# Attention over four layers: two-part float32r scores in the second layer, strip-wise score and max products in the last two, and a lent score tile

### What is the reference?

```python
# x: (16, 128, 32, 32), so n = 1024 positions; conv = 1x1 convolution, float32 throughout
# layer 0: 1 head of 128
h = silu(group_norm(x)); q, k, v = conv(h)
x = x + conv(softmax(q.T @ k / sqrt(128)) @ v)
# layer 1: 4 heads of 32
x = x * sigmoid(fc2(relu(fc1(mean(x))))) + x
q, k, v = conv(x); o = v @ softmax(q.T @ k / sqrt(32))   # per head
x = o * sigmoid(conv(o)) + o
# layers 2 and 3: 8 heads of 16 (layer 3 with a group norm ahead)
q, k, v = linear(x); x = x + linear(softmax(q @ k.T / 4) @ v)
```

### What does the change do?

Layer 1's queries and keys are split in two parts, a float32r part and the rest; the four products of parts make 4 x 32 = 128 contraction rows, and each 128x512 half of a score tile is one float32r matmul in place of two bfloat16 ones. The float32r rows share their memory with the bfloat16 rows of the later layers, so the rows of ones that the shift needs are written anew for layer 2. In layers 2 and 3 each score and max matmul of 128 output rows becomes four of 32 output rows, each in its own column strip of the array, with the same moving operand. In layer 1 the value products of the two halves are issued together. In turn 3, from tile 19 on (LONE_FROM), all scores go to one score tile and the two banks of the other are lent to the max tiles.

```diff
+WIDE_TERMS = [("h", "h"), ("h", "l"), ("l", "h"), ("l", "l")]
...
-L1_ROWS = len(TERMS) // 2 * DIM[1]
+L1_ROWS = len(WIDE_TERMS) * DIM[1]
...
+LONE_FROM = (2 * STEPS[1] - LATE_POINTS[1]) // 2 + 2
...
-        q_rows = pair("q_rows", [128, 8, N], BF16)
-        k_rows = pair("k_rows", [128, 8, N], BF16)
+        q_wide = pair("q_wide", [128, HEADS[1], N], F32R)
+        k_wide = pair("k_wide", [128, HEADS[1], N], F32R)
+        q_rows, k_rows = ([rows[:, :, :].bitcast(BF16).rearrange("p h (a n) -> p (h a) n", a=2) for rows in wide]
+                          for wide in (q_wide, k_wide))
...
-        qp = {part: sb(f"q_{part}", [C, N], BF16) for part in "hml"}
-        kp = {part: sb(f"k_{part}", [C, N], BF16) for part in "hml"}
+        q_high, k_high = sb("q_high", [C, N], F32R), sb("k_high", [C, N], F32R)
+        qp, kp = ({"h": high[:, 0:HALF].bitcast(BF16), "m": high[:, HALF:N].bitcast(BF16)} for high in (q_high, k_high))
+        qp["l"], kp["l"] = (sb(f"{n}_low", [C, N], BF16) for n in "qk")
+        ones = sb("ones", [2, 1, N], BF16)
...
+        def score_tile(turn, i):
+
+            return score_ps[0 if turn == CROWDED and i >= LONE_FROM else i % 2]
...
+        side += [score_ps[1][:, half] for half in HALVES]
         beside_at = {(0, n): tile for n, tile in zip(PROJECTED, [score_ps[0][:, HALVES[0]], score_ps[0][:, HALVES[1]],
-                                                                 score_ps[1][:, HALVES[0]], score_ps[1][:, HALVES[1]], *side])}
+                                                                 score_ps[1][:, HALVES[0]], score_ps[1][:, HALVES[1]], *side[0:2]])}
...
-            last_reader, free_at, reserved, clock = [None] * SIDE_BANKS, [0] * SIDE_BANKS, {0, 1}, [0]
+            last_reader, free_at, reserved, clock = [None] * len(side), [0] * len(side), {0, 1, 3, 4}, [0]
...
+            def strips(tile, left, right):
+
+                for strip in range(4):
+                    rows = slice(32 * strip, 32 * strip + 32)
+                    ins = pe.matmul(tile[rows, :], left[:, rows], right, start=True, stop=True, tile_position=(0, 32 * strip))
+                return ins
...
-                    pe.matmul(tile[:, :], q_rows[s][0:SPLIT, h, chunk(c)], k_rows[s][0:SPLIT, h, keys],
-                              start=True, stop=True).then_inc(S["max_tile"], 1)
+                    strips(tile, q_rows[s][0:SPLIT, h, chunk(c)], k_rows[s][0:SPLIT, h, keys]).then_inc(S["max_tile"], 1)
...
+            def lend_tile():
+
+                for i in (3, 4):
+                    reserved.remove(i)
+                    last_reader[i], free_at[i] = ("rows_max_ready", row_tiles_done[0] - 1), clock[0]
+
+            def call_in_tile():
+
+                for i in (3, 4):
+                    reserved.add(i)
+                    name, n = last_reader[i]
+                    pe.wait_ge(S[name], t[name].value(n))
+
+            def scores(s, layer, i, before, halves=(0, 1), first=None, alone=False):
...
-                        pe.wait_ge(S["rows_max_ready"], t["rows_max_ready"].value(row_tiles_done[0] - 1))
+                        pe.wait_ge(S["rows_max_ready"], t["rows_max_ready"].value(row_tiles_done[0] - (0 if alone else 1)))
...
-                tile = score_ps[n % 2]
+                tile = score_ps[0 if alone else n % 2]
...
-                        keys = HALVES[j]
-                        for a in (h, 4 + h):
-                            ins = pe.matmul(tile[:, keys], q_rows[s][0:L1_ROWS, a, chunk(c)], k_rows[s][0:L1_ROWS, a, keys],
-                                            start=a == h, stop=a != h)
+                        ins = pe.matmul(tile[:, HALVES[j]], q_wide[s][0:L1_ROWS, h, chunk(c)], k_wide[s][0:L1_ROWS, h, HALVES[j]],
+                                        start=True, stop=True)
...
-                        ins = pe.matmul(tile[:, HALVES[j]], k_rows[s][0:SHIFT, h, chunk(c)], q_rows[s][0:SHIFT, h, HALVES[u % 2]],
-                                        start=True, stop=True)
+                        ins = strips(tile[:, HALVES[j]], k_rows[s][0:SHIFT, h, chunk(c)], q_rows[s][0:SHIFT, h, HALVES[u % 2]])
...
+                        if point == 2 * (LONE_FROM - 1):
+                            lend_tile()
...
-                        scores(s, layer, i + 1, slot_layer(turn - 1)[1], (0, 1) if late else [j])
+                        if turn == CROWDED + 1 and i == 0 and j == 0:
+                            call_in_tile()
+                        scores(s, layer, i + 1, slot_layer(turn - 1)[1], (0, 1) if late else [j],
+                               alone=turn == CROWDED and i + 1 >= LONE_FROM)
...
-                        if i >= 6 and i % 4 == 2:
-                            mix1(i // 4 - 1, j)
+                        if i >= 6 and i % 4 == 2 and j == 1:
+                            for part in range(2):
+                                mix1(i // 4 - 1, part)
...
+            def stack_wide(rows, source, side, part):
+
+                for i, term in enumerate(WIDE_TERMS):
+                    if term[side] == part:
+                        sp.dma_start(rows[i:L1_ROWS:len(WIDE_TERMS), :, :].bitcast(F32), source).then_inc(S["rows_landed"], 16)
+
+            def wide_rows(s):
+
+                yield from idle(2)
+                sp.wait_ge(S["q_wide_high"], t["q_wide_high"].next())
+                stack_wide(q_wide[s], q_high[:, :].bitcast(F32), 0, "h")
+                yield from idle(3)
+                sp.wait_ge(S["k_wide_high"], t["k_wide_high"].next())
+                stack_wide(k_wide[s], k_high[:, :].bitcast(F32), 1, "h")
+                yield
+                sp.wait_ge(S["q_wide_low"], t["q_wide_low"].next())
+                stack_wide(q_wide[s], q[s][:, :], 0, "l")
+                yield from idle(2)
+                sp.wait_ge(S["k_wide_low"], t["k_wide_low"].next())
+                stack_wide(k_wide[s], k[s][:, :], 1, "l")
+                yield from idle(WIDE_STEPS - 8)
...
+            def split_wide(s):
+
+                yield from idle(2)
+                for name, whole, high in (("q", q[s], q_high), ("k", k[s], k_high)):
+                    pool.wait_ge(S[f"{name}_wide_high"], t[f"{name}_wide_high"].next())
+                    for i, half in enumerate(HALVES):
+                        ins = pool.tensor_tensor(whole[:, half], whole[:, half], high[:, half].bitcast(F32), ALU.subtract)
+                        if i == 0:
+                            yield
+                    ins.then_inc(S[f"{name}_wide_low"], 1)
+                    yield from idle(2)
+                yield from idle(WIDE_STEPS - 8)
...
+            def split_wide(turn, s):
+
+                act.wait_ge(S["beside_taken"], taken.value(USE[turn, "q1"]))
+                act.activation(q_high[:, HALVES[0]], q[s][:, HALVES[0]], ACT.Copy)
+                yield
+                act.activation(q_high[:, HALVES[1]], q[s][:, HALVES[1]], ACT.Copy).then_inc(S["q_wide_high"], 1)
+                yield from idle(WIDE_STEPS - 1)
...
+                vec.tensor_copy(k_high[:, :], k[s][:, :]).then_inc(S["k_wide_high"], 1)
...
-                            vec.tensor_scalar(probs[:, n % RING, :], score_ps[n % 2][:, :], -SCALE[0] if layer == 0 else -1.0, None,
+                            vec.tensor_scalar(probs[:, n % RING, :], score_tile(turn, i)[:, :], -SCALE[0] if layer == 0 else -1.0, None,
```

More of the change, by code:

```diff
@@ L29 @@
 F32 = mybir.dt.float32
+F32R = mybir.dt.float32r
 BF16 = mybir.dt.bfloat16
@@ L140 @@
 V_STEPS = 2 * 2
+WIDE_STEPS = 10
 SPLIT_STEPS = 14
@@ L146 @@
     NORM_STEPS + SILU_STEPS + QK_STEPS + V_STEPS,
-    MIX_STEPS + EXCITE_STEPS + QK_STEPS + SPLIT_STEPS + LAND_STEPS[1],
+    MIX_STEPS + EXCITE_STEPS + QK_STEPS + WIDE_STEPS + LAND_STEPS[1],
     GATE_STEPS + QK_STEPS + SPLIT_STEPS + LAND_STEPS[2] + AHEAD,
@@ L338, in build @@
             xn_ready=1, scaled=1, q_high=1, q_rest=1, q_middle=1, q_low=1, k_high=1, k_rest=1, k_middle=1, k_low=1,
+            q_wide_high=1, q_wide_low=1, k_wide_high=1, k_wide_low=1,
             rows_landed=16, den_landed=16, inv_ready=1, inv_landed=16, pooled_ready=1, gain_ready=1, vec_did=1,
             x0=16, x1=16, stored=16, columns_in=16, first_in=16, rest_in=16, derived_ready=1, power_ready=1, pads_ready=1,
-            ones_ready=1, fold_full=1, fold_taken=1, ones_landed=16, groups_in=16,
+            ones_ready=1, fold_full=1, fold_taken=1, groups_in=16,
             spread_full=1, spread_taken=1, unit_scaled=1,
@@ L386, in setup @@
                 ins.then_inc(S["beside_full"], 1)
-            last_reader, free_at, reserved, clock = [None] * SIDE_BANKS, [0] * SIDE_BANKS, {0, 1}, [0]
+            last_reader, free_at, reserved, clock = [None] * len(side), [0] * len(side), {0, 1, 3, 4}, [0]
             def take_side(reader, count, hold):
-                i = min((i for i in range(SIDE_BANKS) if i not in reserved), key=lambda i: free_at[i])
+                i = min((i for i in range(len(side)) if i not in reserved), key=lambda i: free_at[i])
```

(51 more changed lines are left out.)

### Where does the old version spend its time?

One profiled execution on the slowest core, in us unless ns is written; L12 is line 12 of the kernel. 1 busy time (PEld: TensorE's weight loads), 2 busy tenths in 40 slices (PEclk: granted clock), 3 DMA queues, 4 the chain that ended last, 5 costly groups with the idle time before them and its releaser, 6 DMA issues.

```text
span 695.4 us, 8643 instructions; the slowest of 8 cores (686.7 to 695.4 us)
## 1 busy us (share of the span) xinstructions
PE 639.6 (92%) x3225; PEld 222.6 (32%) x3225; DVE 506.1 (73%) x917; ACT 428.6 (62%) x550; POOL 85.4 (12%) x90
## 2 busy tenths in 40 slices
PE   5889889998898778999999999999999999999996
PEld 4445454232322221332332323232233233232222
DVE  3553465577576984889989787989886998988561
ACT  3463545687683333676676667776757776677582
POOL 3000050041060000022000203200201300002000
PEclk9999999999997977999999999999999999999998
DMA  5000070043070000024000002500000700000000
GB/s 156 0 1 0 1 182 0 1 115 67 0 182 1 0 0 1 1 78 105 1 1 3 4 1 57 127 2 3 3 1 14 170 0 1 6 2 0 1 31 30
DMA packets 13675, 23.56 MB, mean 34 GB/s; under 512 B 3108, under 2 KB 3364, under 8 KB 13506
## 3 DMA queue, kind: packets, MB, share of 16 engines
q1 hardware_dynamic: 13346, 22.94, 13.4%
q10 hardware_dynamic: 288, 0.08, 0.1%
HBM read 2.65 MB, written 1.05 MB: 5 GB/s over the span
## 4 chain that ended last, share of the span: by engine, by line
PE 73%; DVE 13%; issue 6%; ACT 5%; POOL 2%; DMA 1%; DVEq 0%; ACTq 0%; POOLq 0%
PE mix_ps L669 16%; PE side_ps L504 16%; PE score_ps L612 14%; DVE row_max L1373 6%; PE mix_ps L640 4%; PE score_ps L604 4%; PE side_ps L419 4%; DVE probs L1506 3%; PE mix_ps L658 2%; PE score_ps L598 2%; PE side_ps L428 2%; PE side_ps L658 2%; PE side_ps L480 2%; ACT probs L1204 1%; ACT probs L1198 1%
## 5 line engine op out<-in xcount | busy, mean ns | idle before, releaser
L1373 DVE TENSOR_REDUCE row_max<-side_ps 128x1 f32<-128x512 f32 x512 | 323.1, 683 | 62.7 <-PE side_ps L504 61.7
L1204 ACT ACTIVATE probs<-score_ps 128x1024 f32<-128x1024 f32 x256 | 250.0, 1021 | 104.1 <-PE score_ps L612 104.0
L504 PE MATMUL side_ps<-k_rows,q_rows 96*128 96x512 bf16 x512 | 197.4, 389 | 15.1 <-DVE row_max L1373 12.6
L612 PE MATMUL score_ps<-q_rows,k_rows 98*128 98x512 bf16 x512 | 171.8, 380 | 1.9 <-ACT probs L1204 1.3
L1198 ACT ACTIVATE probs<-probs,row_shift 128x1024 f32<-128x1024 f32 x80 | 91.5, 1145 | 83.7 <-DVE probs L1506 83.7
L669 PE MATMUL mix_ps<-probs,v_pad 128*32 128x512 f32 x1024 | 136.4, 605 | 0.6 <-ACT probs L1204 0.6
L1506 DVE TENSOR_SCALAR_CACHE_REDUCE probs<-score_ps 128x1024 f32<-128x1024 f32 x80 | 96.9, 1219 | 39.8 <-PE score_ps L604 27.0
L504 PEld LDWEIGHTS side_ps<-k_rows,q_rows 96*128 96x128 bf16 x512 | 49.4, 97 | 174.3 <-DVE row_max L1373 112.7
L604 PE MATMUL score_ps<-k_rows,q_rows 96*128 96x512 bf16 x256 | 70.8, 399 | 5.2 <-DVE probs L1506 4.7
L612 PEld LDWEIGHTS score_ps<-q_rows,k_rows 98*128 98x128 bf16 x512 | 49.2, 98 | 63.2 <-ACT probs L1204 14.6
L979 POOL TENSOR_TENSOR y<-y,xn 128x512 f32<-128x512 f32 x12 | 15.2, 1268 | 218.3 <-ACT xn L1105 218.3
(11 more groups left out here) (139 smaller groups left out, 447.1 us busy)
## 6 DMA issues: line engine op xcount, KB each, us to landing
q_rows<-q_h SPq DMA_DIRECT2D x18, 256.0 KB, 3.9
k_rows<-k_h SPq DMA_DIRECT2D x18, 256.0 KB, 4.5
q_rows<-q_m SPq DMA_DIRECT2D x12, 256.0 KB, 5.2
k_rows<-k_m SPq DMA_DIRECT2D x12, 256.0 KB, 4.6
q_rows<-q_l SPq DMA_DIRECT2D x6, 256.0 KB, 4.0
k_rows<-k_l SPq DMA_DIRECT2D x6, 256.0 KB, 4.7
weights_sb<-weights SPq DMA_DIRECT2D x1, 1168.0 KB, 11.5
x_in<-x SPq DMA_DIRECT2D x2, 512.0 KB, 7.2
```

Of the source, the lines that this page charges most:

```text
L504: pe.matmul(tile[:, :], q_rows[s][0:SPLIT, h, chunk(c)], k_rows[s][0:SPLIT, h, keys], start=True, stop=True).then_inc(S["max_tile"], 1)
L612: ins = pe.matmul(tile[:, HALVES[j]], k_rows[s][0:SHIFT, h, chunk(c)], q_rows[s][0:SHIFT, h, HALVES[u % 2]], start=True, stop=True)
L1204: act.activation(probs[:, n % RING, :], score_ps[n % 2][:, :], ACT.Exp, scale=SCALE[layer]).then_inc(S["probs_ready"], 1)
L1373: vec.tensor_reduce(row_max[s][:, i:i + 1], tile[:, :], AX.X, ALU.max).then_inc(S["max_taken"], 1)
```

### How fast was the old version?

| what | before |
|---|---|
| measured time, median of 3 | 697.23 us (696.59 to 697.87) |
| profiled execution | span 695.4 us on the slowest core, cores from 686.7 to 695.4 |
| TensorE (PE) busy | 639.6 us (92%), 3225 matmul records |
| VectorE (DVE) busy | 506.1 us (73%) |
| ScalarE (ACT) busy | 428.6 us (62%) |
| max tile products, L504, 96x512 bf16 x512 | 197.4 us, mean 389 ns; 12.6 us idle before, for DVE L1373 |
| max reductions, L1373 x512 | 323.1 us, mean 683 ns; 62.7 us idle before |
| scores of layers 2 and 3, L612 x512 | 171.8 us, mean 380 ns |
| scores of layer 1, L604 x256 | 70.8 us, mean 399 ns |
| value products, L669 x1024 | 136.4 us, mean 605 ns |
| layers 0 and 1: DVE L1506 and ACT L1198, one tile | 1219 ns and 1145 ns |
| busy in 350 to 375 us (layer 2) | PE 25.00, DVE 22.61, ACT 16.79 us of 25 |
| granted clock in that stretch | 1.00 |

### What did the forecast say?

The prediction took TensorE, with VectorE close behind, to bound layers 2 and 3, and VectorE the end of turn 3. Its sum was 697 - 19 (strips) - 8 (float32r) = 670 us, range 647 to 697.

### What happened to the run time?

Change in run time: -2.8%.

The kernel took 677.52 us (median of four runs, 677.14 to 677.96) against 697.55 us beside it: ratio 0.9721, 95% interval 0.9698 to 0.9745. The profiled execution has a span of 675.6 us on its slowest core (cores 669.8 to 675.6); its mean granted clock fell to 0.954 from 0.974. In some executions the cores of one die ran at a lower granted clock and took some per cent longer; the ratios here leave these out (the medians are of all runs and would move by less than 0.5 us), and of the one trace that was taken in such an execution only the six cores outside it are read.

A forecast was written before the change was run, and what follows sets the result against it.

The forecast's parts named there:

- 19 us by strips in layers 2 and 3: Layers 2 and 3: strips take 0.15 us off each of 128 rounds, 19 us in all.
- 8 us by float32r in layer 1: Layer 1, 48 tiles before the max tiles: float32r products gain up to 14 us, counted as 8.
- nothing at the end of turn 3: End of turn 3, bound by VectorE: more banks help, less TensorE work may cost clock, together nothing.
- The mechanism of the strips: Layers 2 and 3: some 0.2 us of a round is handing over between full-width and 32-column products; strips remove most.
- The feared lower clock: Fewer layer 1 products or denser later strips cost a fifth of the clock over half the last 400 us: about 50 us.
- The step that failed there: Layers 2 and 3: 0.15 us off each of 128 two-tile rounds, 19 us.
- the next limit: Layers 2 and 3: VectorE's 2.48 us plus negations and waits between banks then set about 2.68 us a round.
- at most 1.2 us in four tiles: Layer 1: VectorE and ScalarE need about 5.4 of 6.61 us per four tiles, capping the float32r gain at 1.2 us.
- The slower side that I named: Clock falls through TensorE gaps, from fewer layer 1 products or denser strips: time near 720 us; slower had chance 0.14.

### Why the direction was right and two of the terms were not

I had forecast 670 us (647 to 697) from three terms: 19 us by strips in layers 2 and 3, 8 us by float32r in layer 1, nothing at the end of turn 3. The kernel went from 697.6 to 677.5 us.

**Main cause.** The strips. With 32-row strips alone in the old kernel it took 683.3 us, a gain of 13.5; with full-width products put back in the new kernel it took 693.0, a loss of 15.4. In both traces turns 4 to 7 change by 14.5 us (411 against 396.5) and the other turns by less than a microsecond.

**The mechanism of the strips was as argued.** The argument was that time is lost where full-width and 32-column products follow each other. Before, the value products started 0.31 us after the last product, where one product takes 0.22, and held the array 0.99 us. With strips on both sides these are 0.21 and 0.86, and a plain round of two tiles fell from 2.84 to 2.60 us. The feared lower clock in layers 2 and 3 did not come: 1.00 before and after. The Trainium skill, "TensorE: Matmul & The Clock Gate", section "Architectural detail: the array is 16× 32×32, not 1× 128×128", says that a matmul can start on one sub-array while others still load weights; these rows fit that (0.21 us to the value products behind strips, 0.31 behind a full-width product) but do not show it apart. The Trainium skill, "TensorEngine Tiling (Array Packing)", "Restrictions", says that column tiling turns the fast weight load off; no cost of it shows here, four loads of 32 columns took 0.11 us together in the plain round, one of 128 before took 0.10.

**The step that failed there: 0.15 us in each of 128 rounds, 19 us.** Measured by the starts of the value products in the two traces, 64 plain rounds went from 181.9 to 168.1 us, 0.22 each, which is 13.8 of the 14.4 us. The other 63 distances hold preparation work or another mix and went from 222.2 to 221.3 us. The reason is in the timeline. Before, a float32 projection of full width between full-width products:

```profile
288.03 0.38 PE L612 MATMUL score_ps<-q_rows,k_rows 98*128 98x512 bf16 x1
288.25 1.02 PE L419 MATMUL side_ps<-xs,weights_sb 128*128 128x512 f32 x2
289.11 0.38 PE L504 MATMUL side_ps<-k_rows,q_rows 96*128 96x512 bf16 x1
```

After, the same projection between strips:

```profile
284.08 0.39 PE L507 MATMUL score_ps<-q_wide,k_wide 98*32 98x512 bf16 x4
284.40 1.13 PE L437 MATMUL side_ps<-xs,weights_sb 128*128 128x512 f32 x2
285.45 0.40 PE L507 MATMUL side_ps<-k_wide,q_wide 96*32 96x512 bf16 x4
```

From the product ahead of it to the one behind it: 1.08 us before, 1.37 after, 0.29 more for one projection, against 0.24 saved at the value products of that round. In such a round the handing over was not removed, it was moved: off the value products, onto the full-width product that is left. Four distances with projections rose from 3.70, 3.79, 3.90 and 3.82 to 3.77, 3.88, 3.99 and 3.91 us. VectorE, which I had named as the next limit at about 2.68 us a round, was not it: a plain round stands at 2.60 us with TensorE unbroken, and VectorE still waits 29.3 us for max tiles from 280 to 640 us (40.7 before).

**Layer 1's float32r rows: right in size, with a term beside them left out.** The step was that one float32r product in place of two bfloat16 ones gives 8 us in the tiles of layer 1 ahead of the max tiles, and at most 1.2 us in four tiles, since VectorE and ScalarE need 5.4. Such a product has a step of 0.26 us here (four in 1.17 us, the last of 0.39), so two replace four steps of 0.22. In the kernel with the tiles alternating and the value halves apart, where float32r and its preparation are what is new in layer 1, turn 3 ends at 263.0 us, against 270.8 before on the same six cores: 7.8 us, 6.3 of them in turn 2. Four plain tiles took 6.20 us instead of 6.61. But the change also issues the value products of the two halves together, and the forecast put that at nothing without a reason. With the halves together turn 3 ended at 258.4 us, another 4.7, four plain tiles took 5.73 us, and the kernel took 668.6 us instead of 674.9.

**The end of turn 3: wrong.** I had said that VectorE is the limit there, that more banks help and less work may cost clock, together nothing. Turn 3 became 4.6 us longer; without the loan (from tile 19 of turn 3 on all scores in one tile, the banks of the other given to the max tiles) and with the clock held up it took 89.4 us, 6.5 less than before. The row read for that step, 260 to 270 us before, has VectorE busy for 7.37 us of 10 and TensorE for 8.66 at a clock of 0.66, so it does not show VectorE as the limit. Scores in one tile make a closed loop: VectorE reads the tile, TensorE waits for that (2.10 us), computes the next scores, and only then the max tiles behind them in its queue, while VectorE waits (1.27 us). TensorE's gaps go with a granted clock of 0.61 in 60 us (0.80 before), and at the lower level the scores of a tile last 1.22 us instead of 0.73, which makes the loop longer still: 4.31 us for the tile read, against 3.00 for one with the clock at 1.00 (13 tiles in a row average 4.39 us, 3.82 before the change). Letting the tiles alternate again brought 668.6 us, turn 3 from 100.5 to 90.5 us. Keeping the loan and adding four useless products in each of 14 tiles, which held the clock at 1.00 from 210 to 240 us, brought 669.0 us and 91.9. Both together brought only 666.8 us and 89.4, so each edit breaks the same loop. The slower side that I named was a lower clock from fewer products. The lower clock came, in one turn, but the loan drove it: with the same few products and the tiles alternating turn 3 was shorter than before (90.5 against 95.9 us).

By the means over the cores the strips gave 14.7 us in place of 19 and the float32r rows about 8 in place of 8. The joint value products gave 4.7 and the loan took 9.5 (turn 3 ends at 267.9 us with it, at 258.4 without), and both stood at nothing in the sum. That makes 18 us in place of 27, and 0.9 us more behind the last copy gives the 18.9 between the mean spans of the two traces. That the time came within 8 us of the forecast is partly luck: of the two terms that stood at nothing, the gain of one paid for half of the loss of the other.

### What carries over to other kernels?

When a kernel mixes full-width matmuls with column-tiled ones, count the changes between the two kinds (about 0.23 to 0.29 us for one pair here) and not the matmuls: strips pay where they remove changes, and each full-width product left among them takes one back. The same holds for the order of work: two 32-column groups in a row took 1.85 us here where two with full-width products between them took 2.00. A buffer given away so that another queue can run ahead is worth nothing if it closes a loop between two engines that alternated before; look at the wait of the in-order queue behind it. Where an engine bound by another runs with gaps, compare the granted clock of that stretch first (0.61 against 0.80 here): gaps on TensorE came with slower products, and a fill of useless products is a cheap way to price that.

### What did the runs show of the hardware?

- Four strips of 32 columns with the same moving operand last 0.39 us together, as one full product does, and the next four start 0.22 us behind them, the same step as before; four times the instructions made no step longer.
- Adding work made a kernel faster: 56 zero-weight products of 512 columns took 8.5 us off. At the lower clock a group of value products took 1.92 us (turn 3, at 228.00 us, clock 0.50) and at the full clock 1.03 to 1.07. The Trainium skill, "TensorE: Matmul & The Clock Gate", "Part 1: The HAM clock gate (the "warmup" mystery)", gives 1.2 GHz for the idle state against 2.4; the ratio of these two durations, 1.8 to 1.9, nearly agrees.
- A float32r product of 128x512 steps at 0.26 us against 0.22 for bf16, and its 128-column weight load takes 0.19 us where a bf16 one takes 0.10.
